# Layer norm inside a feed-forward: column statistics by TensorE exchanged for row statistics on transposed tiles

## What was changed

The shifted tile is turned by TensorE, four 128x128 transposes for each chunk, so that a token lies on a partition. DVE takes mean and variance along each row with `bn_stats` and `bn_aggr`, adds eps, and POOL raises the sum to the power of -0.5. DVE makes the shift -mean x rs, ScalarE applies scale and shift to each of the four tiles, TensorE turns them back, and ScalarE applies gamma and beta on the way out of PSUM. The mean and variance matmuls, the subtraction, the square, Ln, Exp, the scaling and POOL's gamma/beta are gone, and the table set loaded ahead on ScalarE is the one of gelu.

```diff
@@ -2153,14 +2153,17 @@
 
     S, R = STEPS, 2 * ROUNDS
     FT = 3
-    OUT_AT, MEAN_AT, VAR_AT = 4, 5, 6
+    OUT_AT, ROWS_AT, BACK_AT = 4, 5, 6
     with ExitStack() as mem:
         buf = on_chip(nc, mem)
 
         w1, w2, b1, b2, gb = weights
-        hs, xc, sq, sd = buf("ln_hs", P, 3, 2, T), buf("ln_xc", P, 3, C), buf("ln_sq", P, 2, C), buf("ln_sd", P, 2, C)
+        hs, rows = buf("ln_hs", P, 3, 2, T), buf("ln_rows", P, 2, 4, P)
+        st, mv = buf("ln_stats", P, 2, 4, 6), buf("ln_moments", P, R, 4, 2)
+        rs, shift = buf("ln_scale", P, R, 4), buf("ln_shift", P, R, 4)
         h = buf("h_norm", P, 4, C)
         gg, hd, gate = buf("gelu_g", P, 3, C), buf("hid3", P, 3, C), buf("gate", P, 2, C)
+
         def flat(n):
             return hs[:, n % 3].rearrange("p b t -> p (b t)")
 
@@ -2168,7 +2171,7 @@
             for e in range(-3 * FT, FT * R):
                 yield e, e // FT, e % FT
 
-        with Stage(1, copied=R, mean=R, centered=R, squared=R, variance=R, logged=R, deviation=R, scaled=R, normed=R,
+        with Stage(1, copied=R, mean=R, centered=R, squared=R, variance=R, logged=R, deviation=R, scaled=R, normed=R, v1=R,
                    gate_ps=FT * R, up=FT * R, gelu=FT * R, gated=FT * R, down=FT * R, added=R,
                    **{name: R * (out is not None) for name in ("tanh", "fused", "weighed", "both")}), nc.Block() as block:
             @block.sync
@@ -2188,32 +2191,31 @@
                     if n < R:
                         seqs = m["xn"][:, n * C:(n + 1) * C].rearrange("p (b t) -> p b t", b=2)
                         pool.wait_ge(*S["mean"].at(0, n - 3))
-                        pool.wait_ge(*S["centered"].at(0, n - 3))
-                        pool.wait_ge(*S["normed"].at(0, n - 2))
+                        pool.wait_ge(*S["deviation"].at(0, n - 2))
                         pool.tensor_copy(hs[0:64, n % 3], seqs[0:64])
                         pool.tensor_copy(hs[64:128, n % 3, :, 1:T], seqs[64:128, :, 0:T - 1]).then_inc(*S["copied"].inc)
                         pool.wait_ge(*S["copied"].at(0, n))
                     if n >= 1:
-                        pool.wait_ge(*S["scaled"].at(0, n - 1))
-                        pool.wait_ge(*S["up"].at(0, FT * (n - 4) - 1))
-                        pool.wait_ge(*S["gate_ps"].at(0, FT * (n - 4) - 1))
-                        pool.tensor_scalar(h[:, (n - 1) % 4], xc[:, (n - 1) % 3], gb[:, 0:1], gb[:, 1:2], ALU.mult, ALU.add)\
-                            .then_inc(*S["normed"].inc)
+                        pool.wait_ge(*S["v1"].at(0, n - 1))
+                        pool.tensor_tensor(rs[:, n - 1], rs[:, n - 1], m["half"][:, 0:4], ALU.pow).then_inc(*S["deviation"].inc)
 
             @block.tensor
             def _(pe):
                 for e, c, f in steps():
-                    if f == 2 and c + 3 < R:
-                        n = c + 3
-                        pe.wait_ge(*S["squared"].at(0, n))
-                        pe.wait_ge(*S["logged"].at(0, n - 2))
-                        pe.matmul(ps[:, VAR_AT + n % 2], m["mean"][:], sq[:, n % 2], start=True, stop=True)\
-                            .then_inc(*S["variance"].inc)
                     if f == 0 and c + 3 < R:
                         n = c + 3
                         pe.wait_ge(*S["copied"].at(0, n))
-                        pe.wait_ge(*S["centered"].at(0, n - 1))
-                        pe.matmul(ps[:, MEAN_AT], m["mean"][:], flat(n), start=True, stop=True).then_inc(*S["mean"].inc)
+                        pe.wait_ge(*S["scaled"].at(0, n - 1))
+                        for t in range(4):
+                            mm = pe.transpose(ps[:, ROWS_AT, t * P:(t + 1) * P], flat(n)[:, t * P:(t + 1) * P], m["ident"][:])
+                        mm.then_inc(*S["mean"].inc)
+                    if f == 0 and 0 <= c + 2 < R:
+                        n = c + 2
+                        pe.wait_ge(*S["scaled"].at(0, n))
+                        pe.wait_ge(*S["normed"].at(0, n - 2))
+                        for t in range(4):
+                            mm = pe.transpose(ps[:, BACK_AT + n % 2, t * P:(t + 1) * P], rows[:, n % 2, t], m["ident"][:])
+                        mm.then_inc(*S["logged"].inc)
                     if e >= 0:
                         pe.wait_ge(*S["gated"].at(0, e))
                         if f == 0:
@@ -2234,7 +2236,7 @@
 
             @block.scalar
             def _(act):
-                act.preload_act_table_set("natural_log_exp_and_others")
+                act.preload_act_table_set("gelu_and_others")
 
                 def sigmoid(c):
                     act.wait_ge(*S["added"].at(0, c))
@@ -2247,19 +2249,21 @@
                         act.wait_ge(*S["gated"].at(0, e - 3))
                         act.activation(gg[:, e % 3], ps[:, 2 * (e % 2) + 1], ACT.Gelu, bias=b1[:, 1, f:f + 1])\
                             .then_inc(*S["gelu"].inc)
-                    if f == 0 and 0 <= c + 2 < R:
-                        n = c + 2
-                        act.wait_ge(*S["variance"].at(0, n))
-                        act.wait_ge(*S["scaled"].at(0, n - 2))
-                        act.activation(sd[:, n % 2], ps[:, VAR_AT + n % 2], ACT.Ln, bias=m["eps"][:, 0:1])\
-                            .then_inc(*S["logged"].inc)
-                        act.wait_ge(*S["logged"].at(0, n))
-                        act.activation(sd[:, n % 2], sd[:, n % 2], ACT.Exp, scale=-0.5).then_inc(*S["deviation"].inc)
                     if f == 2 and c + 3 < R:
                         n = c + 3
                         act.wait_ge(*S["centered"].at(0, n))
-                        act.wait_ge(*S["variance"].at(0, n - 2))
-                        act.activation(sq[:, n % 2], xc[:, n % 3], ACT.Square).then_inc(*S["squared"].inc)
+                        act.wait_ge(*S["logged"].at(0, n - 2))
+                        for t in range(4):
+                            last = act.activation(rows[:, n % 2, t], ps[:, ROWS_AT, t * P:(t + 1) * P], ACT.Identity,
+                                                  scale=rs[:, n, t:t + 1], bias=shift[:, n, t:t + 1])
+                        last.then_inc(*S["scaled"].inc)
+                    if f == 0 and 0 <= c + 2 < R:
+                        n = c + 2
+                        act.wait_ge(*S["logged"].at(0, n))
+                        act.wait_ge(*S["up"].at(0, FT * (n - 3) - 1))
+                        act.wait_ge(*S["gate_ps"].at(0, FT * (n - 3) - 1))
+                        act.activation(h[:, n % 4], ps[:, BACK_AT + n % 2], ACT.Identity, scale=gb[:, 0:1], bias=gb[:, 1:2])\
+                            .then_inc(*S["normed"].inc)
                     if out is not None and f == 1 and c >= 1:
                         sigmoid(c - 1)
                 if out is not None:
@@ -2293,16 +2297,23 @@
                                                  ALU.mult).then_inc(*S["gated"].inc)
                     if f == 0 and c >= 1:
                         add(c - 1)
-                    if f == 0 and 0 <= c + 2 < R:
-                        n = c + 2
-                        dve.wait_ge(*S["deviation"].at(0, n))
-                        dve.wait_ge(*S["squared"].at(0, n))
-                        dve.tensor_tensor(xc[:, n % 3], xc[:, n % 3], sd[:, n % 2], ALU.mult).then_inc(*S["scaled"].inc)
                     if f == 1 and c + 3 < R:
                         n = c + 3
                         dve.wait_ge(*S["mean"].at(0, n))
-                        dve.wait_ge(*S["normed"].at(0, n - 3))
-                        dve.tensor_tensor(xc[:, n % 3], flat(n), ps[:, MEAN_AT], ALU.subtract).then_inc(*S["centered"].inc)
+                        for t in range(4):
+                            last = dve.bn_stats(st[:, n % 2, t], ps[:, ROWS_AT, t * P:(t + 1) * P])
+                        last.then_inc(*S["squared"].inc)
+                        dve.wait_ge(*S["squared"].at(0, n))
+                        for t in range(4):
+                            last = dve.bn_aggr(mv[:, n, t], st[:, n % 2, t])
+                        last.then_inc(*S["variance"].inc)
+                        dve.wait_ge(*S["variance"].at(0, n))
+                        dve.tensor_scalar(rs[:, n], mv[:, n, :, 1], EPS, None, ALU.add).then_inc(*S["v1"].inc)
+                    if f == 2 and c + 3 < R:
+                        n = c + 3
+                        dve.wait_ge(*S["deviation"].at(0, n))
+                        dve.scalar_tensor_tensor(shift[:, n], mv[:, n, :, 0], -1.0, rs[:, n], ALU.mult, ALU.mult)\
+                            .then_inc(*S["centered"].inc)
                     if out is not None and f == 2 and c >= 1:
                         finish(c - 1)
                 add(R - 1)
```

## The computation

```python
def _layer(x, wqkv, qs, ksc, wo, lg, lb, w1, b1, w2, b2):
    ...                                  # local attention
    x = x + o @ wo
    h = shift_token(x)                   # second half of the features comes from the token before
    mu = h.mean(-1, keepdims=True)
    var = h.var(-1, keepdims=True)
    h = (h - mu) / jnp.sqrt(var + 1e-05) * lg + lb
    h = h @ w1 + b1                      # 128 -> 2 x 341, padded to 2 x 384 in the kernel
    a, g = jnp.split(h, 2, axis=-1)
    h = a * jax.nn.gelu(g, approximate=False)
    x = x + h @ w2 + b2                  # 341 -> 128
    return x
```

## Where the time went without the edit

| what | before |
|---|---|
| device time, median of 3 | 3130.24 us (3124.16 to 3334.51) |
| the profiled execution | 3113.36 us, span 3111.6 us |
| granted TensorE clock, mean of the span | 0.962 |
| busy over the span | PE 92%, DVE 68%, ACT 67%, POOL 33% |
| first block's feed-forward | about 2147 us to 2285 us |
| second block's feed-forward | about 2975 us to the end |

### Profiler output for the unedited kernel

One profiled execution on the slowest core, in us unless ns is written; L12 is line 12 of the kernel. 1 busy time (PEld: TensorE's weight loads), 2 busy tenths in 40 slices (PEclk: granted clock), 3 DMA queues, 4 the chain that ended last, 5 costly groups with the idle time before them and its releaser, 6 DMA issues. The chain is left out here.

```text
span 3111.6 us, 64366 instructions
## 1 busy us (share of the span) xinstructions
PE 2867.9 (92%) x19916; PEld 1800.0 (58%) x19916; DVE 2120.9 (68%) x3260; ACT 2077.8 (67%) x5545; POOL 1022.5 (33%) x1164
## 2 busy tenths in 40 slices
PE   6899999997999799778799999998989999999899
PEld 3577896763744234435466666665435666666543
DVE  4666555666844689657688878885437878888656
ACT  4466565667733744263388888886858888888686
POOL 0233343330000033110255555552225555555321
PEclk9899998999999999889899999998999999999999
DMA  4200220000000000220000000000000000000000
GB/s 137 75 20 21 59 66 18 20 17 12 1 15 1 0 1 1 55 31 0 26 2 0 0 0 0 0 0 19 1 8 2 0 0 0 0 0 0 1 21 34
DMA packets 82988, 51.48 MB, mean 17 GB/s; under 512 B 28848, under 2 KB 75568, under 8 KB 82864
## 3 DMA queue, kind: packets, MB, share of 16 engines
q1 hardware_dynamic: 78768, 41.56, 4.8%
q0 software_dynamic: 4096, 8.40, 0.9%
HBM read 31.59 MB, written 18.35 MB: 16 GB/s over the span
## 5 line engine op out<-in xcount | busy, mean ns | idle before, releaser
L1887 PE MATMUL banks<-weights,hf 128*128 128x512 f32 x768 | 436.8, 652 | 23.9 <-POOL hf L346 11.3
L2015 ACT ACTIVATE probs<-banks,minus_max,rnorm 128x128 f32<-128x128 f32 x1024 | 455.2, 465 | 3.1 <-DVE minus_max L2100 3.1
L1925 POOL TENSOR_TENSOR qk_cross<-qk_raw,rope_scaled 128x512 f32<-128x512 f32 x256 | 326.2, 1275 | 50.8 <-DVE minus_max L2100 33.3
L2080 DVE COPY probs_t<-banks 128x512 f32<-128x512 f32 x256 | 175.9, 687 | 134.6 <-PE banks L1865 134.0
L2015 ACT ACTIVATION_READ_ACCUMULATOR probs<-banks,minus_max,rnorm 128x1 f32 x1024 | 217.9, 213 | 0.0
L1935 POOL TENSOR_TENSOR qk_rot<-qk_rot,rnorm 128x512 f32<-128x512 f32 x128 | 133.6, 1044 | 256.4 <-DVE qk_rot L2133 244.0
L718 ACT ACTIVATE probs<-banks,minus_max 128x128 f32<-128x128 f32 (+1 forms) x512 | 208.3, 426 | 14.0 <-DVE minus_max L757 12.0
L2096 DVE TENSOR_REDUCE minus_raw<-banks 128x8 f32<-128x1024 f32 x128 | 156.8, 1225 | 55.5 <-PE banks L1852 32.4
L1879 PE MATMUL banks<-v_tok,probs_t 128*64 128x64 f32 x3072 | 174.6, 228 | 8.8 <-DVE probs_t L2080 3.8
L1879 PEld LDWEIGHTS banks<-v_tok,probs_t 128*64 128x64 f32 x3072 | 139.2, 137 | 71.4 <-issue 42.5
L2114 DVE TENSOR_REDUCE sumsq<-qk_sq 128x16 f32<-128x1024 f32 x128 | 154.8, 1209 | 27.0 <-issue 19.9
(11 more groups left out here) (343 smaller groups left out, 7126.4 us busy)
## 6 DMA issues: line engine op xcount, KB each, us to landing
sorted_x<-zero_rows SPq DMA_DIRECT2D x10, 512.0 KB, 6.3
rows_in<-sorted_x SPq DMA_DIRECT2D x18, 256.0 KB, 3.1
sorted_y<-rows_out SPq DMA_DIRECT2D x18, 256.0 KB, 2.4
x_res<-in_x SPq DMA_DIRECT2D x8, 512.0 KB, 6.6
out_x<-x_res SPq DMA_DIRECT2D x16, 256.0 KB, 2.0
w1b<-in_L_ffn_w SPq DMA_DIRECT2D x8, 256.0 KB, 4.5
s_branch<-in_L_ffn_w SPq DMA_DIRECT2D x8, 256.0 KB, 6.5
w1g<-in_L_ffn_W SPq DMA_DIRECT2D x8, 256.0 KB, 3.0
```

The costliest lines, as they stand in the source:

```text
L1887: pe.matmul(ps[:, misc(k, j)], hf[:, n // 2 % 2, 0, n % 2 * P:(n % 2 + 1) * P], wqkv[:, w:w + QW], start=True, stop=True).then_inc(*S[name ...
L1925: return pool.tensor_tensor(by_half(tw[:, n, at]), by_half(qk[:, n, at])[:, :, ::-1, :], tab[:, n, 2 * w + 1].rearrange("p (a d) -> p a d" ...
L2015: last = act.activation(pr[:, k % 2, head], ps[:, 2 * (k % 2) + par, c * P:(c + 1) * P], ACT.Exp, scale=rn[:, k % 4, head:head + 1], bias= ...
L2080: dve.tensor_copy(pt[:, h], ps[:, 4]).then_inc(*S["turned_sb"].inc)
```

## Expected

TensorE was taken as the feed-forwards' limit; after the change, averaging a 9.5 us cross-engine chain with 8.15 us of TensorE work gave an 8.8 us period. 26 x 0.6 = 16 us off 3130 gave 3114 us, range 3098 to 3140.

## On the chip

The kernel needs nearly the same time, 0.47% less.

The kernel after takes 3114.11 us (median of 6, 3110.96 to 3114.94) against 3131.29 us for the kernel before beside it; the ratio is 0.9953, 95% interval 0.9941 to 0.9964. Timed again later against the kernel before on one chip, it came to 3114.21 us against 3125.45 us, ratio 0.9972 (0.9960 to 0.9983). The quotients of the medians are 0.9945 and 0.9964; they differ from the ratios, but lie inside their intervals. One execution of the kernel before, 3334.51 us, was in a slow state (6.7% above the fastest) and is left out of the ratio.

What follows compares the result with a forecast made beforehand.

Steps and rivals of the forecast that it cites:

- The cost of the transposes: On TensorE in each feed-forward chunk: eight added transposes, estimated at 0.43 us for four when streamed among other matmuls.
- the floor of 8.6 us: TensorE's own work per feed-forward chunk after the change: 9 x 0.86 us of matmuls plus 0.86 us of transposes.
- the longer chain of the norm: From the transposes back to the next chunk's first down matmul, across engines: about 9.5 us, keeping the period above 8.6 us.
- The averaging of chain and TensorE work: Steady chunks: 9.5 us of chain spans almost two passes of TensorE's 8.15 us other work; period (9.5 + 8.15) / 2 = 8.8 us.
- Terms of the chain: Per chunk, among others: transposes 0.65, gamma/beta 0.7, bn_stats, bn_aggr and eps about 2.0, four row activations 1.6 us.
- The slower course that the prediction feared: POOL's power and small DVE operations cost 2 to 3 us more: chain 12 us, period 10.1 us, time about 3147 us.
- The term of the fill and the end: Beginning and end of each feed-forward block: fill and drain were to stay about the same.
- 26 shorter periods: About 13 chunks in each of the two blocks, each 0.6 us shorter: 16 us in all.
- ScalarE's relief: Square, Ln, Exp and table loads leaving ScalarE in the feed-forwards: not the limit, so worth nothing by itself.

## Looking back

### Why the prediction was right in its time, and where its sum was not

**The main cause of the outcome.** The kernel became 0.3 to 0.5% faster because TensorE, which the feed-forwards of the kernel before kept busy without a gap (90.00 of 90 us; a chunk has eleven matmuls of 0.86 us and took 9.44 us), lost two 128x512 matmuls of 0.86 us in each chunk and got eight short transposes that take 0.86 us together. TensorE's work fell from 9.44 to 8.6 us for a chunk; with a wait removed, the period did fall to 8.66 us. But the period of the changed kernel, from one chunk to the next, is 9.17 us, since the norm on rows closes a loop over TensorE, ScalarE, DVE and POOL that is longer than TensorE's work: only 0.27 of 0.86 us stays. The feed-forwards, 338.4 us together, lost 10.8 us in the traces: 6.6 us by shorter periods, the rest at their beginnings and ends.

**What was right.** TensorE was the limit before: with ScalarE's table loads taken out of the old kernel (which then leaves out the inverse root) the period stayed at 9.44 us. The cost of the transposes, 0.43 us for four among other matmuls (2217.13 to 2217.56 us in the trace of after), was right, and so was the floor of 8.6 us, TensorE's own work for a chunk. That the floor would not be met, because of the longer chain of the norm, was right too.

**The step that failed: the form of the chain.** The prediction ended the chain at the residual add, ahead of the next chunk's first down matmul, and let it span two passes, so that a microsecond of chain would cost half a microsecond: 8.8 us. The chain that holds TensorE ends earlier and closes within one pass. ScalarE has the next chunk's first gelu behind its four row activations; a gate matmul waits for that gelu; and the next transposes stand behind this gate matmul on TensorE. Read from starts in the trace, the loop is: both sets of transposes 1.07, gamma and beta 0.68, gelu 0.71, gated 0.67, statistics and eps with the hand-over to POOL 1.64, power 1.04, shift 0.20, row activations 1.38, gelu 0.84, gate matmul until the next transposes 0.94: 9.17 us, the whole period. With POOL's power done twice the period rose by 0.97 us for 0.98 us of work; with 0.43 us more work for TensorE in the wait it didn't rise at all (9.12 us); with that one gelu moved ahead of the row activations it fell to 8.66 us in the first block (in the second to 8.66 and 9.21 us in turn, as a wait for the residual add shows there). The averaging of chain and TensorE work is refuted by the first of these.

**Terms of the chain.** They were off in both directions. Groups of instructions of after, first feed-forward (count, busy us, mean ns, idle before):

```profile
L2200 POOL TENSOR_TENSOR ln_scale<-ln_scale,minus_half 128x4 f32<-128x4 f32 x14 | 14.1, 1010 | 82.8 <-DVE ln_scale L2311 82.8
...
L2304 DVE BATCH_NORM_STATS2 ln_stats<-banks 128x6 f32<-128x128 f32 x59 | 13.0, 282 | 9.8 <-PE banks L2210 9.8
```

The statistics with eps take 1.5 us (0.88, 0.38 and 0.17 with gaps), not 2.0. The power takes 1.01 us on POOL for 128x4 elements, where the prediction's chain has no term for it, only a DVE instruction of 0.75 us at that place: DVE waits 0.50 us for it. Gamma and beta took 0.78 us, not 0.7 (the next instruction starts after 0.68), and the row activations 1.50 us for four, not 1.6. The slower course that the prediction feared, 2 to 3 us more for the power and the small DVE operations, did not come about. (By the Trainium skill, "ScalarE: Activation LUTs", What ACT_TABLE_LOAD costs, a 128x128 activation with scale and bias as pointers comes to about 0.48 us, an estimate; measured are 0.456 us each, which overlap.)

**The term of the fill and the end.** The prediction held the fill (until the first residual add) and the last passes the same, and took all of its 16 us from 26 shorter periods. The periods gave 6.6 us (24 of them), the fill 1.9 us and the last passes 2.3 us. ScalarE's relief was called worth nothing by itself; that holds for the steady part, but the old kernel without the table loads was 6.8 us shorter in its feed-forwards, all of it at their beginnings and ends; TensorE's matmuls were the same in it, so they were not the limit there. How much of the changed kernel's 1.9 us comes from that was not separated.

**Why the time came out nevertheless.** 3114 us was predicted and 3114.1 us measured, but that is luck and not the sum's merit: 10.8 us come from the feed-forwards, and the remaining 6 us of the difference of the two medians, 17.2 us, are, as far as the runs show, a spread of code that the change doesn't touch. Timed again, the same two kernels lay 11.2 us apart, ratio 0.9972 (0.9960 to 0.9983), which is what the traces of the feed-forwards give. In the four other kernels that were measured (the power done twice, more work for TensorE, the gelu moved, no table loads) the medians, too, differ from that of before by what the feed-forwards differ in the traces, within 1.6 us. The unchanged code took 2773 to 2792 us in the traces; the execution of before that was profiled first was at least 12.6 us ahead of all seven others when the second layer's norm began (720.9 us against 733.5 to 740.6 us). What makes that spread was not studied.

### What to carry to other kernels

When work is taken off a saturated engine and given to a longer chain across the others, write the chain as a loop: follow each engine's own order of instructions, not the data alone, until it comes back to the same instruction of the next chunk; the period is the larger of the loop and the busiest engine's work, and a term of the loop counts in full. An instruction that is ready early but stands behind a late one on its engine (here a gelu behind the row activations) can be all that closes the loop; moving it here took a further 10.5 us off the feed-forwards. And where the expected difference is some microseconds of three milliseconds, compare the changed stages in the traces: two whole executions may differ by more in code that is the same.

### What the runs showed of the hardware that was not expected

In the second feed-forward of after, POOL's copy of the next tile meets DVE's sums. Timeline of after:

```profile
3063.80 0.68 DVE L2277 SCALAR_TENSOR_TENSOR gate<-gate,xn 128x512 f32<-128x512 f32 x1
3063.82 1.13 POOL L2195 COPY ln_hs<-xn 64x512 f32<-64x512 f32 x1
...
3064.51 0.98 DVE L2280 TENSOR_TENSOR gate<-gate,s_branch 128x512 f32<-128x512 f32 x1
...
3064.99 0.98 POOL L2196 COPY ln_hs<-xn 64x510 f32<-64x510 f32 x1
...
3065.53 0.98 DVE L2282 SCALAR_TENSOR_TENSOR x_res<-gate,x_res 128x512 f32<-128x512 f32 x1
```

POOL's copies take 1.13 and 0.98 us in place of 0.60 and 0.61 us in the first block, and DVE's two instructions 0.98 us in place of 0.69 us in before. Together they are done in 2.71 us (3063.80 to 3066.51). This recurs in ten of the sixteen chunks. (The Trainium skill, "SBUF — State Buffer", Summary: rules for kernel authors, says that a DVE instruction with two SBUF inputs and a GpSimd one that reads SBUF block each other, the second until the first finishes; the slowing agrees, but the five alone would take 3.3 us in a row, 3 x 0.69 + 0.60 + 0.61, so here they are not wholly one after the other: in the timeline each of the four behind the first ends 0.47 to 0.54 us after the one before it, 0.13 to 0.15 us sooner than if it had begun only there.) The period of the second block is 9.17 us as in the first, so it costs nothing there; only when the gelu had been moved did the late residual add become a wait, 0.38 us in every other chunk.

TensorE's first matmul behind a wait holds the next one up: 0.94 us from the gate matmul that waited to the next instruction, against 0.88 us where the extra matmul had filled the wait and 0.86 us in an unbroken run. This accounts for the period that more work made shorter, 9.12 in place of 9.17 us.
